# The attention layer's orders of work laid out anew

### What is the reference?

```python
q = jnp.einsum('bte,fe->btf', x, Wq).reshape(b, t, H, D).transpose(0, 2, 1, 3)
k = ...; v = ...                                  # the same with Wk and Wv
attn = jnp.einsum('bhtd,bhsd->bhts', q, k) * scale
attn = attn + bias.transpose(2, 0, 1)[None]
attn = jnp.where(causal[None, None], -jnp.inf, attn)
attn = jax.nn.softmax(attn, axis=-1)
out = jnp.einsum('bhts,bhsd->bhtd', attn, v).transpose(0, 2, 1, 3).reshape(b, t, H * D)
return jnp.einsum('btf,ef->bte', out, Wo)
```

### Which lines change?

The moments of the exponential, the reciprocal and scaling, and the output's sum are changed; the exponential's wait on the turns of the group that used its buffers before is written in another form; SyncE's loads and moves are laid out in the same list of moments; the swap scratch of queries is guarded between the two head pairs; the zero-padded buffers of the last chunk are two instead of one; GpSimd scales with one operation instead of two. The moments of TensorE's pieces stay as they were.

```diff
-            timed += [(n, "scores", n), (n + 0.9, "exp", n), (n + 1.05, "scale", n)]
+            timed += [(n, "scores", n), (n + 1.0, "exp", n), (n + 1.5, "scale", n)]
...
-            timed += [(t + after - 0.05, "out", G)]
+            timed += [(chunk_time(last_of[G]) + (1.2 if G % 2 else 1.4) + 0.05, "out", G)]
...
+        timed += [(-20.0, "w_load", 0), (-17.75, "w_high", 0)]
...
+        timed += [(21.6, "wo_load", 0)]
+        timed += [(-15.5, "near_load", 0), (0.8, "near_load", 1)]
+        for stage in range(3):
+            timed += [(-9.0 + 1.2 * stage, "move", (0, stage)), (8.5 + 1.2 * stage, "move", (1, stage))]
...
             def exp(it, n, b, k):
-                g, r = (n // 4) % 2, n % 4
-                act.wait_ge(s_low, it * UNITS + n + UNITS + 1)
-
-                before = first_of[n // 4] + 4 * g + r - NCH // HEADS
-                act.wait_ge(s_tr, it * NCH + NCH + before + 1)
...
+                G = n // 4
+                if G >= 2:
+                    act.wait_ge(s_tr, at_tr(it, last_of[G - 2]))
+                else:
+                    act.wait_ge(s_tr, at_tr(it - 1, last_of[GROUPS + G - 2]))
+                act.wait_ge(s_low, at_low(it, n))
...
-                nc.gpsimd.tensor_scalar(rows[:], rows[:], recip[:, n:n + 1], 1.0, ALU.mult,
-                                        ALU.mult).then_inc(s_nm, 1)
+                nc.gpsimd.tensor_scalar(probs[n % NB][:], probs[n % NB][:], recip[:, n:n + 1], None,
+                                        ALU.mult).then_inc(s_sc, 1)
...
+            def w_load(it, _, b, turn):
+                if not (isinstance(it, int) and it == 0):
+                    sp.wait_ge(s_ws, it * 3)
...
+                    if j == 1:
+                        sp.wait_ge(s_dup[0], (it + 1) * sum(MOVES) * 16)
+                    elif not (isinstance(it, int) and it == 0):
+                        sp.wait_ge(s_dup[1], it * sum(MOVES) * 16)
...
-            def reciprocal(it, n, b, k):
-                dve.wait_ge(s_exp, it * UNITS + n + 1 + 2)
+            def recip_of(it, n, b, k):
+                wait_apart(dve, s_pass, s_exp, at_exp(it, n))
...
-            def out_sum(it, G, b, k):
+            def out_add(it, G, b, k):
                 j, h, g = G // 4, (G // 2) % 2, G % 2
+                if G < 2:
+                    dve.wait_ge(s_mr, pair1_index(b, k, 5 + 2 * G) + 1)
```

More of the change, by code:

```diff
@@ L922 @@
 NEAR = 2 * P
-FAR_REL = 2 * P
 MASKED = 2.0 ** 100
@@ L954, in attention @@
         w_raw = sb("w_raw", [P, DK, WCOLS])
+        wo = [sb(f"wo{j}", [P, DM]) for j in range(BODY)]
         near = [sb(f"near{n}", [P, SEQ]) for n in range(HEADS)]
-        wo = [sb(f"wo{j}", [P, DM]) for j in range(BODY)]
         Q = [[sb(f"q{j}{h}", [P, SEQ], F32R) for h in range(2)] for j in range(BODY)]
@@ L962, in attention @@
         q_swap = sb("q_swap", [DH, SEQ], F32R)
-        MOVES = 9
+        MOVES = (5, 3, 1)
         V = [sb(f"v{j}", [P, NB, 2, 2, DH], F32R) for j in range(BODY)]
         v_stage = sb("v_stage", [P, NB, 2, DH])
-        probs = [[sb(f"probs{g}{r}", [P, (4 * g + r + 1) * P]) for r in range(4)] for g in range(2)]
+        probs = [sb(f"probs{i}", [P, (i + 1) * P]) for i in range(2 * 4)]
         pt_hi = [sb(f"pt_hi{i}", [P, CH], F32R) for i in range(PTS)]
         pt_lo = [sb(f"pt_lo{i}", [P, CH], F32R) for i in range(PTS)]
-        last_hi = sb("last_hi", [P, 2 * P], F32R)
-        last_lo = sb("last_lo", [P, 2 * P], F32R)
+        last_hi = [sb(f"last_hi{g}", [P, 2 * P], F32R) for g in range(2)]
+        last_lo = [sb(f"last_lo{g}", [P, 2 * P], F32R) for g in range(2)]
         low = sb("low", [P, UNITS])
@@ L1006, in attention @@
         s_rc = sem("recip_ready")
[L1007 to L1010, removed]
+        s_sc = sem("probs_scaled")
+        s_tr = sem("probs_turned")
+        s_th = sem("probs_high_ready")
+        s_tl = sem("probs_low_ready")
         s_pv = sem("pv_done")
         s_ol = sem("out_low_ready")
-        s_os = sem("out_sum_ready")
+        s_oa = sem("out_added")
         TURNS = NPAIR // BODY
@@ L1021, in attention, with row_of @@
         first_of = [chunks.index((G, 0)) for G in range(GROUPS)]
+        last_of = [first_of[G] + 4 * (G % 2) + 3 for G in range(GROUPS)]
+        def row_of(m):
+            G, j = chunks[m]
+            return max(0, j - 4 * (G % 2))
         tasks = ([("k", 1, 0), ("k", 1, 1), ("q", 1, 0), ("q", 1, 1)]
@@ L1034, in attention, with chunk_time @@
         SPAN = UNITS
+        def chunk_time(m):
+            G, j = chunks[m]
+            return 4 * G + 6.1 + (j / 2 if G % 2 else j)
         timed = []
         for n in range(UNITS):
-            timed += [(n, "scores", n), (n + 0.9, "exp", n), (n + 1.05, "scale", n)]
+            timed += [(n, "scores", n), (n + 1.0, "exp", n), (n + 1.5, "scale", n)]
+        for m in range(NCH):
+            t, after = chunk_time(m), (1.2 if chunks[m][0] % 2 else 1.4)
+            timed += [(t, "turn", m), (t + after, "pv", m)]
         for G in range(GROUPS):
[L1039 to L1043, removed]
-            timed += [(t + after - 0.05, "out", G)]
+            timed += [(chunk_time(last_of[G]) + (1.2 if G % 2 else 1.4) + 0.05, "out", G)]
         for m, (kind, j, c) in enumerate(tasks):
             start, pace = ((1.3, 2.0), (40.6, 0.8), (-14.7, 1.4), (-8.6, 1.8))[m // 4]
-            when = start + (m % 4) * pace
-            timed += [(when, "misc", m)]
-        timed += [(-17.75, "w_high", 0)] + [(-17.9 + c * 0.4, "w_low", c) for c in range(3)]
+            timed += [(start + (m % 4) * pace, "misc", m)]
+        timed += [(-20.0, "w_load", 0), (-17.75, "w_high", 0)]
+        for c in range(3):
+            timed += [(-17.9 + 0.4 * c, "w_low", c)]
         timed += [(8.9, "v_high", 0), (9.6, "v_low", 0), (11.4, "v_low", 1)]
+        timed += [(21.6, "wo_load", 0)]
+        timed += [(-15.5, "near_load", 0), (0.8, "near_load", 1)]
+        for stage in range(3):
+            timed += [(-9.0 + 1.2 * stage, "move", (0, stage)), (8.5 + 1.2 * stage, "move", (1, stage))]
         norm = [(8.6, "stats", 0), (9.6, "rstd", 0), (10.6, "normalize", 0), (12.3, "x_turn", 0), (12.9, "x_turn", 1),
@@ L1062, in window @@
             for t, kind, arg in timed:
-                shift = -int(t // SPAN)
-                events.append((t + moved.get((eng, kind), 0) + shift * SPAN, kind, arg, shift))
+                at = t + moved.get((eng, kind), 0)
+                shift = -int(at // SPAN)
+                events.append((at + shift * SPAN, kind, arg, shift))
             if new_batch:
                 events += [(t, kind, arg, 1) for t, kind, arg in norm]
-            for _, kind, arg, shift in sorted(events):
+            for _, kind, arg, shift in sorted(events, key=lambda e: (e[0], e[1], str(e[2]))):
                 present = {-1: prev, 0: main, 1: nxt}[shift]
@@ L1081, in window @@
                         do[kind](b + 1 if main else b, arg)
+                    elif eng == "sp":
+                        wrap = isinstance(k, int)
+                        turn = k + shift
+                        do[kind](b * TURNS + turn, arg, b + turn // TURNS if wrap else b, turn % TURNS if wrap else turn)
                     else:
@@ L1101, in head_index, with pair1_index, cols_of, high_of @@
             return b * BMISC + TURNX + k * MISC + m - (MISC - NHEAD)
-        def chunk_buffers(m):
-            G, j = chunks[m]
[L1106 to L1109, removed]
+        def pair1_index(b, k, m):
+            return b * BMISC + TURNX + NHEAD + k * MISC + m
+        def cols_of(m):
+            return slice(row_of(m) * P, CH)
+        def high_of(m):
+            G, j = chunks[m]
+            return last_hi[G % 2][:, P:] if row_of(m) == 3 else pt_hi[m % PTS][:, cols_of(m)]
+        def low_of(m):
+            G, j = chunks[m]
+            return last_lo[G % 2][:, P:] if row_of(m) == 3 else pt_lo[m % PTS][:, cols_of(m)]
+        def at_low(it, n):
+            return it * UNITS + n + 1
+        def at_exp(it, n):
+            return it * UNITS + n + 1 + 2
+        def at_rc(it, n):
+            return it * UNITS + n + 1
+        def at_sc(it, n):
+            return it * UNITS + n + 1
+        def at_tr(it, m):
+            return it * NCH + m + 1 + NCH
+        def at_th(it, m):
+            return it * NCH + m + 1
+        def at_tl(it, m):
+            return it * NCH + m + 1 + 2
+        def at_pv(it, m):
+            return it * NCH + m + 1 + PTS
+        def at_oa(it, G):
+            return it * GROUPS + G + 1 + 1
         block = ctx.enter_context(nc.Block())
@@ L1115, in _ @@
             sp.dma_start(ident[:], a["ident"]).then_inc(s_c, 16)
[L1117 to L1174, removed]
@@ new lines, in _, with wo_load @@
+            sp.wait_ge(s_go, 3)
+            def w_load(it, _, b, turn):
+                if not (isinstance(it, int) and it == 0):
+                    sp.wait_ge(s_ws, it * 3)
+                sp.dma_start(w_raw[:], a["w_qkv"][bass.ds(turn, 1)].rearrange(
```

(138 more changed lines are left out.)

### What did one profiled run look like?

The page is one execution under the profiler, slowest core; times in us unless marked ns, Lnnn a source line. Parts: engine busy times, 40 slices in busy tenths (PEclk is TensorE's granted clock), DMA queues, the critical chain, the costliest instruction groups (busy, mean ns, idle before and its releaser), DMA issues. The chain is left out here.

```text
span 2272.9 us, 40834 instructions
## 1 busy us (share of the span) xinstructions
PE 1916.3 (84%) x10708; PEld 1588.8 (70%) x10709; DVE 1464.4 (64%) x3489; ACT 1291.9 (57%) x2927; POOL 746.4 (33%) x900
## 2 busy tenths in 40 slices
PE   7999746899989888989889988998999852999991
PEld 5677535777778777777777777777777622888881
DVE  5899834677788767778777778777877661222222
ACT  5877514667767657667666666666766520333330
POOL 1677722333332323333323333333233124000005
PEclk9999869899999999999999999999999975999996
DMA  8300004223322422233223322332242005332225
GB/s 187 101 1 1 1 20 94 64 66 76 79 70 49 102 62 63 65 79 75 71 49 89 84 51 66 70 84 71 49 102 54 1 15 190 123 127 88 86 88 157
DMA packets 87745, 168.82 MB, mean 74 GB/s; under 512 B 18903, under 2 KB 62712, under 8 KB 86264
## 3 DMA queue, kind: packets, MB, share of 16 engines
q1 hardware_dynamic: 73096, 152.83, 27.0%
q0 software_dynamic: 3072, 8.39, 1.1%
q10 hardware_dynamic: 11376, 5.41, 0.9%
HBM read 134.21 MB, written 21.89 MB: 69 GB/s over the span
## 5 line engine op out<-in xcount | busy, mean ns | idle before, releaser
L1199 POOL TENSOR_SCALAR probs<-probs,recip 128x128 f32<-128x128 f32 (+7 forms) x512 | 383.4, 751 | 942.4 <-DVE recip L1429 941.6
L1337 ACT ACTIVATE probs<-scores,low 128x128 f32<-128x128 f32 (+7 forms) x512 | 381.7, 746 | 137.8 <-DVE low L1424 73.3
L1345 ACT CAST pt_hi<-turned 128x512 fp32r<-128x512 f32 (+2 forms) x640 | 333.4, 521 | 134.2 <-PE turned L1262 122.3
L1424 DVE CUSTOM_DVE_ANT_0 scores<-scores,near 128x128 f32<-128x128 f32 (+7 forms) x512 | 390.3, 762 | 21.2 <-PE scores L1252 10.8
L1434 DVE TENSOR_TENSOR pt_lo<-turned,pt_hi 128x512 fp32r<-128x512 f32 (+2 forms) x640 | 384.5, 607 | 19.5 <-ACT pt_hi L1345 16.8
L1262 PE MATMUL turned<-ident,probs 128*128 128x128 f32 x2304 | 387.2, 277 | 5.9 <-DVE pt_lo L1434 5.6
L1281 PE MATMUL outs<-pt_hi,v 128*128 128x512 f32 (+2 forms) x640 | 287.3, 449 | 87.5 <-DVE o_t L1440 59.9
L1262 PEld LDWEIGHTS turned<-ident,probs 128*128 128x128 f32 x2304 | 287.8, 143 | 59.3 <-DVE pt_lo L1434 17.4
L1251 PE MATMUL scores<-k_hi,q 128*128 128x512 f32 (+2 forms) x768 | 286.3, 373 | 26.8 <-issue 17.6
L1252 PE MATMUL scores<-k_lo,q 128*128 128x512 f32 (+2 forms) x768 | 265.8, 354 | 0.0
L1282 PE MATMUL outs<-pt_lo,v 128*128 128x512 f32 (+2 forms) x640 | 237.9, 372 | 0.0
(11 more groups left out here) (253 smaller groups left out, 3708.9 us busy)
## 6 DMA issues: line engine op xcount, KB each, us to landing
weights<-in_w_moe SPq DMA_DIRECT2D x41, 2048.0 KB
k_hi<-k_hi SPq DMA_DIRECT2D x96, 256.0 KB, 2.9
k_lo<-k_lo SPq DMA_DIRECT2D x96, 256.0 KB, 4.3
w_raw<-in_w_qkv SPq DMA_DIRECT2D x16, 768.0 KB, 4.3
near<-bias_rows SPq DMA_DIRECT2D x64, 128.0 KB, 2.1
q_swap<-q SPq DMA_DIRECT2D x32, 256.0 KB, 5.0
q<-q SPq DMA_DIRECT2D x32, 256.0 KB, 4.2
q<-q_swap SPq DMA_DIRECT2D x32, 256.0 KB, 2.9
```

The lines of the kernel that those rows point to most:

```text
L1199: nc.gpsimd.tensor_scalar(rows[:], rows[:], recip[:, n:n + 1], 1.0, ALU.mult, ALU.mult).then_inc(s_nm, 1)
L1337: nc.scalar.activation(probs[g][r][:], scores[n % 2][:, 0:width], ACT.Exp, bias=low[:, n:n + 1], scale=-1.0, accum_out=total[:, n:n + 1]). ...
L1345: nc.scalar.copy(hi[:, cols], turned[m % 2][:, out]).then_inc(s_th, 1)
L1424: nc.vector.tensor_tensor_reduce(cols, cols, near[n // NB][:, SEQ - width:], 1.0, 3.0e38, ALU.add, ALU.min, low[:, n:n + 1]).then_inc(s_lo ...
```

### How long did it take before?

| | before |
|---|---|
| median of three runs | 2272.12 us |
| the profiled execution's own time | 2274.72 us |
| its span in the trace | 2272.9 us |
| TensorE busy | 1916.3 us (84%) |
| VectorE busy | 1464.4 us (64%) |
| ScalarE busy | 1291.9 us (57%) |
| GpSimd busy | 746.4 us (33%) |
| in 1000 to 1400 us: TensorE, VectorE, ScalarE busy | 359.81, 301.60, 262.77 us |
| granted clock there | 0.95 |

### Faster or slower?

Run time went up by 9.1%.

The changed kernel takes 2480.29 us (median of three runs, 2475.76 to 2481.37), against 2272.12 us: a ratio of 1.0906, 95% interval 1.0877 to 1.0935, so 208 us slower. The forecast had the sign, but only 40 of these 208 us.

What follows compares the result with a forecast made beforehand. TensorE was taken to set the attention's pace. 2272 us plus 58 (odd-group stalls) plus 5 (even groups) minus 15 (VectorE's freed waits) gave 2320, taken as 2312 because TensorE's other waits shrink; range 2280 to 2340 us.

Steps and rivals of the forecast that it cites:

- The single scaling operation runs on GpSimd, which idles: GpSimd's scaling of probabilities in the attention: the one-operation form was given no cost, as the engine has idle time.
- A stall of 0.9 us: TensorE's scores wait for the exponential, held until group G-2's last turn, at 64 odd groups: 58 us lost.
- 5 us were allowed: Even groups' exponential of 128 columns under the new wait: next to nothing to pay, 5 us allowed.
- TensorE's other waits shrink: In the same group as the stall, TensorE coming late waits less elsewhere: 2320 us lowered to 2312.
- I credit 15 us: VectorE's reciprocal no longer waits 78.9 us behind its exponential; TensorE waited only 23.4 us for low parts: 15 us gained.
- way to the other side: VectorE's freed waits mostly return TensorE's 78.9 us shadow, odd-group stalls are absorbed: about 2255 us; faster by over 0.2%: 0.12.
- the 78.9 us: VectorE's reciprocal's wait right behind its exponential; the way to the other side called it TensorE's shadow, mostly returned.
- The loads and moves of SyncE stay hidden: SyncE's loads and moves, laid out anew, had slack and were given no cost.

### Why was the prediction wrong?

The main cause of the slowdown is a form of instruction. GpSimd scales the probabilities with one multiplication instead of two, and the form with one is more than twice as slow: 1566 ns instead of 696 for 128x512. With the two-operation form put back and nothing else, the kernel fell from 2480 to 2298 us, 183 of the 208 us; so without this term the forecast of 2312 us would have been 14 us too high, its other errors cancelling in part. The second cause is the exponential's wait for the last transposes of the group that used its buffer: 60 us on top of the fast scaling (2237 to 2298 us), 92 on top of the slow one (2389 to 2480).

- **"The single scaling operation runs on GpSimd, which idles": this step failed.** It put the term at nothing by the engine's idle time, without a price for the new form. The trace before had priced the two-operation form alone, by its rows 0.84 ns a column ((1126 - 696) / 512); the new form takes 2.50 ns ((2844 - 1566) / 512). The Trainium skill's page "GPSIMD Engine Reference", section "Elementwise — side-by-side cycle accounting", gives 1.03 cycles an element for bodies with k of at most 2, read here as operations an element; at the 1.2 GHz stated there that is an estimated 0.86 ns. The trace agrees for two multiplications (0.84 ns) and disagrees for one (2.50 ns), and the measurement decides. Why the form with less arithmetic is slower no run shows.
- **Idle time on GpSimd was no slack, because the result has a deadline.** The four scalings of an odd group now take 9.46 us (1.89 + 2.21 + 2.52 + 2.84), where they took 3.86, and the transposes of the group wait for the last. TensorE waited 112 us for scaled probabilities, and after one such wait of 3.08 us the granted clock was 0.59 over 4.2 us. With the two-operation form put back, its busy time was 67 us shorter (1924.4 instead of 1991.8).
- **"A stall of 0.9 us" at each odd group, 58 us in all: right in mechanism, its size in part by luck.** With fast scaling the new wait cost 60 us. The trace shows the path as forecast: the exponential starts 0.11 us after the last transpose, the next scores 0.05 us after its sum. But the stall was 0.70 us, at 63 of the 64 odd groups, and 44 us in all; even groups showed none, where 5 us were allowed. Another 13 us, which the forecast had no term for, are in TensorE's busy time. Nor did TensorE's other waits shrink, for which 8 us were taken off: those ahead of transposes and value products were 65 us without the new wait and 64 with it.
- **"I credit 15 us" for VectorE's freed waits: too small.** With two-operation scaling and the old wait, the changed kernel took 2237 us, 35 us less than the kernel before, and with the reciprocal's moment also put back 2297 us: the moment alone is worth 60 us there. So the forecast's way to the other side was half true: the freed waits (the 78.9 us in it are VectorE's wait, not TensorE's) return much, but the stall at odd groups was not absorbed. The credit came from one row of TensorE's waits; between these two kernels TensorE's wait for low parts ahead of the value products falls from 53 to 13 us, its wait there for output sums from 47 to 40, and the rest of the 60 us was not traced. With the slow scaling the moment cuts the other way too: a later reciprocal starts a longer scaling. In the kernel before, one-operation scaling cost 52 us, in the new order 151 us, and TensorE's wait for it was 37 and 104 us. With the change whole and only the moment put back, that wait fell from 112 to 46 us, yet the time fell by 25 us alone: VectorE's reciprocal again stood waiting for exponentials, 267 us in all, and TensorE waited 93 us for low parts where it had waited 18.
- **"The loads and moves of SyncE stay hidden": no trace speaks against it, but it was not run alone.** Once the scaling's form, the exponential's wait and the reciprocal's moment are put back, the rest of the change costs 22 us. No wait for a load or a move that the trace names is longer there, and the wait of TensorE that grew is for VectorE's low parts (from 27 to 53 us). A candidate, with no term in the forecast, is the reciprocal's wait, now an instruction of its own: 0.14 us pass from the exponential's sum to the reciprocal instead of 0.03. SyncE's order and the later moments of the exponential and the output's sum are others. None was run alone, and the cause of the 22 us stays open.

Taken apart, the 208 us are 35 us gained by the rest of the change, 60 lost to the wait, 151 to the scaling, and 31 more because the two stand together, but for rounding.

### What carries over to other kernels?

Price an instruction by a row of the same form, operations and operands included, before calling a rewrite free; a form with less arithmetic can be the slower one, and an engine's idle share doesn't hide a result that another engine is about to need. When a buffer's reuse wait is rewritten as a simpler, later event, find where that event stands in the other engine's order: here it stood just ahead of work that waited for the waiter. Costs on one pipeline need not add: here each of the two made the other about 31 us dearer.

### What did the runs show of the hardware?

GpSimd's `tensor_scalar` in place on float32 tiles of 128x512 took on the mean 692 to 696 ns as two multiplications (a factor for each partition, then 1.0), 704 ns as multiply-add with two constants, 1565 to 1567 ns as a single multiplication with the same factor for each partition, and 1997 ns as maximum-minimum with two constants. The single multiplication took as long in the old order as in the new (1565 and 1566 ns), and its 64 instances in each kernel lie between 1562 and 1572 ns, so it isn't its neighbours on VectorE that slow it.

VectorE's reciprocal, standing in wait, started 0.03 us after ScalarE's sum where the operation itself carried the wait, and 0.14 us after it where the wait was an instruction of its own with a count after it.
